# The rate projection of the semilinear stage in column strips, with a second product that sums and turns

### Which function is being tuned?

```python
q = short_conv(hidden_states @ Wq, conv_q).reshape(b, l, H, HD)     # 512 -> 512
k = short_conv(hidden_states @ Wk, conv_k).reshape(b, l, H, HD)
v = short_conv(hidden_states @ Wv, conv_v).reshape(b, l, H, HD)
lr = jax.nn.softplus(hidden_states @ Wlr + BASE_LR).reshape(b, l, H, 2)   # 512 -> 32, H = 16
...
def step(carry, chunk):          # 2 chunks of 16 tokens
    k_h = softmax(einsum('blhd,bDhd->blhD', kch, W_in)) * lrch[..., 1:]
    q_h = softmax(einsum('blhd,bDhd->blhD', qch, W_in))
    ...
    for _ in range(2):
        ...
        W_in = W_in - lrch[:, :1, :, :1] * G_in
        W_out = W_out - lrch[:, :1, :, 1:] * G_out
```

### What was edited?

The 128 features of each of the four blocks now give a partial rate by themselves: `Wlr`'s 32 columns are the stationary side, the 256 tokens move, and block c writes to partitions 32c to 32c+31 of a new fill, `lp`. ACT copies it to SBUF. A second product takes each 128 tokens of that copy as the stationary side and four unit matrices of 32, stacked, as the moving one; it sums the four partial rates and turns them, so that tokens are on the partitions as before. `lp` stands ahead of `k0` in `FRONT` and in TensorE's order, so all fills behind it move on by one bank, and the ring of four banks has one fill more per round.

```diff
+CSUM = CBAD + 3
+CN = CSUM + 2 * H
+    c[:, CSUM:CSUM + 2 * H] = (p % (2 * H))[:, None] == np.arange(2 * H)[None, :]

 FRONT = [("y0", "dve"), ("y1", "dve"), ("t0", "act"), ("t1", "act"), ("q2", "dve"), ("q1", "dve"), ("v1", "dve"),
-         ("k2", "dve"), ("k0", "dve"), ("lr", "dve"), ("q0", "dve"), ("k1", "dve"), ("v0", "dve"), ("q3", "dve"),
+         ("k2", "dve"), ("lp", "act"), ("k0", "dve"), ("lr", "dve"), ("q0", "dve"), ("k1", "dve"), ("v0", "dve"), ("q3", "dve"),
          ("k3", "dve"), ("v3", "dve"), ("v2", "dve"), ("ra", "dve")]

+                    elif fill == "lp":
+                        pe.wait_ge(*front.free(i, "lp"))
+                        for c in range(KC):
+                            mm = nc.tensor.matmul(front.bank("lp")[c * 2 * H:(c + 1) * 2 * H, 0:GT], Wlr[:, c, :], hT[:, c, :],
+                                                  start=True, stop=True)
+                        mm.then_inc(front.filled.sem, 1)
                     elif fill == "lr":
                         pe.wait_ge(*front.free(i, "lr"))
+                        pe.wait_ge(*front.used(i, "lp"))
                         for part in range(TT):
-                            for c in range(KC):
-                                mm = nc.tensor.matmul(front.bank("lr")[:, part * 2 * H:(part + 1) * 2 * H],
-                                                      hT[:, c, part * P:(part + 1) * P], Wlr[:, c, :],
-                                                      start=(c == 0), stop=(c == KC - 1))
+                            mm = nc.tensor.matmul(front.bank("lr")[:, part * 2 * H:(part + 1) * 2 * H],
+                                                  lp[:, part * P:(part + 1) * P], const[:, CSUM:CSUM + 2 * H], start=True, stop=True)
                         mm.then_inc(front.filled.sem, 1)

                 transposes(i, back, "to0", [at[:, 1, g, :] for g in by_g])
-                go("k0")
+                go("lp", "k0")

+            def rates_part(t):
+                act.wait_ge(*front.full(t.r, "lp"))
+                nc.scalar.activation(lp[:], front.bank("lp")[:, 0:GT], ACT.Copy).then_inc(front.read["act"].sem, 1)

-                ahead("k2", "k0", "q0")
+                ahead("k2")
+                if not last:
+                    rates_part(n)
+                ahead("k0", "q0")

-            base(FIRST, *CONV[:5])
+            base(FIRST, *CONV[:4])
+            rates_part(FIRST)
+            base(FIRST, CONV[4])
```

More of the change, by code:

```diff
@@ L66 @@
 CBAD = CWIN + WQ
-CN = CBAD + 3
+CSUM = CBAD + 3
+CN = CSUM + 2 * H
 def shape_constants():
@@ L1273, in fast_phase @@
         f = [{n: m.sb(f"{n}T{p}", [P, KC, GT]) for n in "qkv"} for p in range(2)]
-        lr = m.sb("lr", [P, TT, 2 * H])
+        lr, lp = m.sb("lr", [P, TT, 2 * H]), m.sb("lp", [P, GT])
         lrs = [m.sb(f"lrs{p}", [P, TT, 2 * H]) for p in range(2)]
```

### Where does the old version spend its time?

The page is one execution under the profiler, slowest core; times in us unless marked ns, Lnnn a source line. Parts: engine busy times, 40 slices in busy tenths (PEclk is TensorE's granted clock), DMA queues, the critical chain, the costliest instruction groups (busy, mean ns, idle before and its releaser), DMA issues. The chain is left out here.

```text
span 1120.1 us, 24092 instructions
## 1 busy us (share of the span) xinstructions
PE 991.4 (89%) x9852; PEld 696.6 (62%) x9852; DVE 715.5 (64%) x1644; ACT 435.9 (39%) x946; POOL 251.9 (22%) x304
## 2 busy tenths in 40 slices
PE   5996499999999967889999999999999868947997
PEld 4885255556555546577776868586777747744443
DVE  4565357767667774478787878878787858341332
ACT  1121135675666662243444434253444425200110
POOL 0434736556555320000000000000000000012553
PEclk9998799999999977899999999999999978756999
DMA  4382301111100110010101010010100122164541
GB/s 149 114 322 80 116 23 43 65 65 49 62 20 20 59 57 22 1 39 1 58 1 58 2 34 26 1 58 1 58 1 21 47 105 77 76 250 162 166 154 39
DMA packets 27824, 75.68 MB, mean 68 GB/s; under 512 B 4606, under 2 KB 9150, under 8 KB 25664
## 3 DMA queue, kind: packets, MB, share of 16 engines
q1 hardware_dynamic: 20256, 53.12, 13.2%
q0 software_dynamic: 5152, 12.59, 3.5%
q10 hardware_dynamic: 2304, 8.39, 1.9%
HBM read 56.79 MB, written 22.81 MB: 71 GB/s over the span
## 5 line engine op out<-in xcount | busy, mean ns | idle before, releaser
L1040 ACT ACTIVATE aw_cT<-aw_psum_av 32x256 f32<-32x256 f32 x128 | 80.2, 626 | 32.2 <-PE aw_psum_av L956 31.1
L2239 PE MATMUL ex_psum_y<-ex_We,ex_gT 128*128 x184 | 85.0, 607 | 0.0
L582 POOL TENSOR_TENSOR aw_wtent<-aw_tent,aw_e 128x800 f32<-128x800 f32 x32 | 49.4, 1544 | 126.6 <-DVE aw_e L578 125.3
L1391 POOL COPY fw_x<-fw_x 128x1024 f32<-128x1024 f32 x4 | 4.2, 1040 | 295.8 <-DMA xh_scr<-fw_x 295.8
L1721 PE MATMUL fw_psum_front<-all_even,all_aWq 128*128 128x256 f32 x256 | 62.9, 395 | 7.0 <-PEq L245 7.0
L1721 PE MATMUL fw_psum_front<-all_even,all_aWk 128*128 128x256 f32 x256 | 61.2, 382 | 0.1
L1721 PE MATMUL fw_psum_front<-all_even,all_aWv 128*128 128x256 f32 x256 | 60.6, 385 | 0.0
L925 PE MATMUL ld_psum_kv<-all_xWv,aw_c 128*128 128x512 f32 x128 | 58.8, 602 | 0.0
L468 PE MATMUL pj_psum_q<-pj_hT,pj_Wq 128*128 128x256 f32 x256 | 58.8, 389 | 0.0
L925 PE MATMUL ld_psum_kv<-all_xWv,all_even 128*128 128x512 f32 x128 | 58.5, 601 | 0.0
L1721 PEld LDWEIGHTS fw_psum_front<-all_even,all_aWq 128*128 128x128 f32 x256 | 49.0, 197 | 14.6 <-issue 7.5
(11 more groups left out here) (283 smaller groups left out, 2166.6 us busy)
## 6 DMA issues: line engine op xcount, KB each, us to landing
ex_We<-expert SPq DMA_DIRECT2D x1, 8192.0 KB, 22.7
aw_craw<-ctx SPq DMA_DIRECT2D x8, 704.0 KB, 4.4
pj_x<-x_tok SPq DMA_DIRECT2D x8, 512.0 KB, 3.8
q_scr<-pj_QT ACTq DMA_DIRECT2D x8, 512.0 KB, 2.8
aw_Qr<-q_scr SPq DMA_DIRECT2D x8, 512.0 KB, 3.3
c_scr<-aw_cT ACTq DMA_DIRECT2D x8, 512.0 KB, 3.2
all_wide<-c_scr SPq DMA_DIRECT2D x8, 512.0 KB, 5.2
all_wide<-x_lb SPq DMA_DIRECT2D x8, 512.0 KB, 5.8
```

The costliest lines, as they stand in the source:

```text
L582: return eng.tensor_tensor(self.wtent[:], self.tent[r][:], bc(self.e[:].rearrange("p u k -> p (u k)"), 2, self.wr), ALU.mult)
L1040: mm = nc.scalar.activation(cT[t.p][rows].rearrange("p c (q b) -> p b c q", b=BG)[:, 2 * j:2 * j + 2], ps_av[rows, :, :, hq * L:(hq + 1) * ...
L1391: nc.gpsimd.tensor_copy(x2[:], x1[t.p][:]).then_inc(kept.sem, 1)
L2239: mm = nc.tensor.matmul(ps_y[:, r % 2, :], gT[r % 2][:, c, :], We[:, bass.ds(which, 1), c, :].rearrange("p o d -> p (o d)"), start=(c == 0 ...
```

### How fast was the old version?

| | before |
|---|---|
| time, median of 3 runs | 1122.31 us (1120.6 to 1123.0) |
| the profiled execution: time, span | 1121.87 us, 1120.1 us |
| TensorE (PE) busy | 991.4 us, 89% |
| VectorE (DVE) busy | 715.5 us, 64% |
| ScalarE (ACT) busy | 435.9 us, 39% |
| the stretch from 620 to 865 us (245 us): PE, DVE, ACT busy | 238.65, 190.90, 102.18 us |
| granted TensorE clock in that stretch | 0.99 |
| `lr` products (L1745) in the whole span | 128 instructions; first 438.9 us, last 868.1 us |

### What was predicted before the run?

TensorE, nearly always busy, with DVE's convolutions close behind, was taken to bound the kernel. The ring returns most of 6 us saved; 0.7 us over seven rounds plus 0.75 us gives 1.5 us gained: 1120.8 us, range 1117.0 to 1124.2.

### What happened to the run time?

Change in run time: -0.29%.

The changed kernel takes 1119.54 us (median of 18 runs, 1117.04 to 1121.19); the kernel before took 1123.07 us (median of its 18 runs). The ratio is 0.9971, with a 95% interval of 0.9964 to 0.9978: faster by 0.29%, some 3.3 us. One of the 18 runs of the kernel before took 1715.4 us, in a slow state; the ratio is of the fast runs and leaves it out.

The account below looks back on a forecast made before the run.

Parts of the forecast that it names:

- The price of the new products: TensorE's rate fills: `lp` 0.54 us and `lr` 0.49 us replace 1.78 us, saving 0.75 us a round.
- The wait of `k0` for the convolution of q1: In the ring, `k0` starts 1.4 us later in one round, losing about 0.1 us; 1.0 us later in the next, leaving 0.3.
- The mean of the two kinds over seven rounds: Averaging the round losing about 0.1 us and the round keeping 0.3 us gives some 0.7 us gained over seven rounds.
- The projections ahead of the first round: Before the first round, with no recurrence between these projections, the full 0.75 us saved is kept.
- ScalarE's copy in idle time: ACT's extra copy, of the new fill `lp`, falls into ACT's idle time; no cost was given.
- The sum of 1.5 us: Whole kernel: some 0.7 us from seven rounds and 0.75 us from the projections ahead of the first, 1.5 us gained.
- The way to a slower time, strips that do not overlap: On TensorE, if the four strips do not overlap, `lp` costs about 1.7 us, every round loses 0.4 us: 1125.6 us.

### Why was the prediction right?

The forecast was 1120.8 us (1117.0 to 1124.2); measured was 1119.54 us, faster by 0.29%. That is faster by over 0.2%, to which the forecast gave a chance of 0.36, and not within 0.2%, which it held likeliest with 0.47.

The main cause of the outcome: TensorE's work for the rates shrinks by some 0.7 us a round, and one more fill in a ring of four banks gives most of the gain back as a wait, since the projection behind the new fill (`k0`) may start only when a later convolution is done. The change acts in a stretch of each round, from the first transposes of the state update to the projection `q0`. It took 5.38 us before in undisturbed rounds, those in which GpSimd's copy does not fall on VectorE's small products. With the new products and no added slot it took 4.55 us, 5.5 us less over seven rounds, and the kernel 1117.58 us. With the slot alone and the old products it took 6.35 us, 6.7 us more over seven rounds, and the kernel 1131.54 us. With both, 5.01 us, and 1.2 us less over seven rounds. The two effects do not add up (0.83 us less and 0.97 us more would make a longer round), because the new fill, 0.65 us long, runs inside the wait that its own slot makes.

Point by point (the steps of the forecast first, then what was measured):

- The price of the new products, 0.54 us for the four strips and 0.49 us for the second product, 0.75 us saved a round. Measured 0.65 and 0.63 us by busy time against 1.97 us for the old products, 0.69 us saved; with the products alone a round was 0.83 us shorter. Right in the difference, though each of the two is 0.1 us dearer. That strips of 32 columns run beside each other was read from other products of the kernel; with the four blocks in one strip the eight instructions lasted 1.91 us instead of 0.64 us, 3.0 times as long. The Trainium skill, page "TensorE: Matmul & The Clock Gate", section "Why this matters for your kernels", says that products whose outputs lie on different groups of 32 partitions run concurrently, 2.38 times as fast for three. The trace agrees, with 3.0 times for four.
- The wait of `k0` for the convolution of q1: forecast to start `k0` 1.4 us later in one kind of round and 1.0 us later in the other, with 0.1 us lost and 0.3 us left. Measured from the first transposes, `k0` started 1.36 us later (2.71 instead of 1.35 us) and 0.98 us later (1.96 instead of 0.98 us) in the same two rounds; 5.75 became 5.77 us, nothing gained, and 5.38 became 5.01 us, 0.37 us gained. Right for both kinds.
- The mean of the two kinds over seven rounds, 0.7 us. Measured 1.2 us: undersized, because the two kinds do not come equally often. The first kind is the round in which GpSimd's copy falls on VectorE's small products. Before the change that was one round of seven; after it the copy fell on them in full in two and in part in one. One round that had been undisturbed went from 5.38 to 5.82 us by this, and the first round, in which no convolution held `k0`, came to 4.80 us. Neither the new collision nor the first round's gain was foreseen.
- The projections ahead of the first round, 0.75 us. They ended 0.94 us sooner, of which 0.37 us is the granted clock in their first two fills and 0.57 us the change: a little less than forecast.
- ScalarE's copy in idle time: in the trace after the change ScalarE stands idle for 1.80 and 1.05 us, waiting for TensorE, right after the copy of 0.4 us, and the product that needs the copy starts without a wait. Right.
- The sum of 1.5 us against 3.3 us measured. The rounds and the projections account for 1.8 us, close to the forecast. The profiled pair differs by 4.5 us, of which 1.7 us is one short stretch at 1.2 GHz in the kernel before, where eight equal instructions took 5.38 us instead of 3.68. For the remaining 1.5 us of the median no run here shows a cause, and that the gain passed 0.2% hangs on it: 1.8 us alone would be 0.16%. Fewer collisions in the runs without a profile would fit; the granted clocks on record differ little, 0.930 on average in the 18 runs after and 0.929 in eight runs before. The kernel before itself differs by 1.1 us between its two sets of runs, 1123.07 and 1121.93 us.
- The way to a slower time, strips that do not overlap, was a true danger and sized too low. Forecast were 0.4 us lost a round and 1125.6 us; with the four blocks in one strip a round lost 0.8 us against the kernel before, and the kernel took 1130.69 us, part of it two stretches of the lower clock.

### What carries over to other kernels?

A fill added to a ring of buffers makes every later fill wait for a reader one step newer. Only a fill that catches up with its reader pays for it; here that was the one right behind the new fill. Look up in the timeline when that reader finishes, before counting the saved work: the slot alone cost 6.7 us over seven rounds, and the products alone brought 5.5 us. A small result can go into an unused part of a bank that comes free anyway; with the partial rates there, the rounds kept the whole 5.5 us.

Narrow stationary operands pay when they sit in different column strips and follow one another: eight instructions with 32 stationary columns and 256 moving ones took 0.64 us over four strips and 1.91 us in one.

### What did the runs show of the hardware?

A copy on GpSimd made two small VectorE products wait: 0.99 us instead of 0.24 us, ending when the copy of 1.04 us ended. With the copy held back until VectorE had written the round's first normalised weights, the products took 0.23 to 0.24 us in all rounds. The Trainium skill, page "SBUF — State Buffer", section "Summary: rules for kernel authors", says that when a VectorE instruction with two SBUF inputs meets a GpSimd instruction that reads SBUF, the second to issue is blocked until the first finishes. The rows agree: the copy starts at 670.80 us and ends at 671.84, the products run from 670.94 to 671.93. VectorE shows no idle time there; the blocked products themselves last longer, so the wait is seen only by comparing equal instructions from round to round.

Within rounds that otherwise run at 2.4 GHz the record of the granted clock has single stretches of 3.4 us at 1.2 GHz, in some traces and not in others; each makes its round 1.7 us longer, 45.30 instead of 43.61 us in the part behind the second transposes. In all six of them the slow products are those of the fill `y0`, eight instructions of 512 columns, 5.28 to 5.38 us instead of 3.68. They follow products of only 16 columns, as they do in every round. The record puts the stretch some 11 us later than the products show it, start to start. So where the record of the clock and the durations of equal instructions differ, the durations tell which work was slow. With a change of 3 us, one such stretch in a single profiled pair shows half as much again; the medians of many runs decide.
